# Attention of a macaron layer: the weighted sums of two key tiles done in one place, four buffers of exponentials instead of three, three stacks of queries and keys instead of four

**Trace summary.** How to read it: one execution, slowest core, us unless ns; L and a number is a source line. 1 busy time by engine, 2 the same in 40 slices (tenths; PEclk the granted TensorE clock), 3 DMA queues, 4 the chain that set the end, 5 groups by cost and what they waited for, 6 DMA issues and landing times. The chain is left out here.

```text
span 1832.0 us, 31576 instructions
## 1 busy us (share of the span) xinstructions
PE 1523.9 (83%) x10976; PEld 1106.2 (60%) x10976; DVE 1250.5 (68%) x3664; ACT 636.0 (35%) x1092; POOL 507.1 (28%) x457
## 2 busy tenths in 40 slices
PE   4239999999933889898998889988843799999997
PEld 2238999999933434453445444543332699999997
DVE  6667667777533778778777877776358677676763
ACT  2113333333201155544454445434610333333321
POOL 2023445444341012111211121112100344444443
PEclk9559999999976588998799879986965899999999
DMA  5423443343232243342334233423020243443322
GB/s 184 144 73 82 87 88 74 84 93 69 33 72 60 60 101 77 78 86 86 80 72 81 92 81 68 81 65 69 2 96 22 89 94 89 87 88 75 82 47 29
DMA packets 84990, 142.87 MB, mean 78 GB/s; under 512 B 10816, under 2 KB 69056, under 8 KB 81728
## 3 DMA queue, kind: packets, MB, share of 16 engines
q1 hardware_dynamic: 60096, 106.72, 22.0%
q0 software_dynamic: 24768, 34.62, 11.3%
HBM read 94.64 MB, written 50.59 MB: 79 GB/s over the span
## 5 line engine op out<-in xcount | busy, mean ns | idle before, releaser
L1466 ACT ACTIVATE expo_a<-bankB_a 128x1024 f32<-128x1024 f32 (+3 forms) x384 | 299.2, 811 | 305.9 <-PE bankB_a L1400 303.4
L842 ACT ACTIVATE act_f<-up 128x512 f32<-128x512 f32 x256 | 153.4, 599 | 474.7 <-PE up L777 464.4
L1383 PE MATMUL bankA_a<-sk_a,sq_a 63*128 63x512 f32 (+3 forms) x768 | 252.3, 464 | 62.3 <-DVE first_top_a L1531 20.3
L795 PE MATMUL down<-w_hi,h_hi 128*128 128x256 f32 x1024 | 289.0, 282 | 2.8 <-DVE h_lo L906 2.8
L795 PE MATMUL down<-w_hi,h_lo 128*128 128x256 f32 x1024 | 289.8, 283 | 0.0
L795 PE MATMUL down<-w_lo,h_hi 128*128 128x256 f32 x1024 | 289.6, 283 | 0.0
L1383 PEld LDWEIGHTS bankA_a<-sk_a,sq_a 63*128 63x128 f32 x768 | 120.4, 209 | 248.2 <-DVE first_top_a L1531 103.7
L899 DVE CAST h_hi<-act_f 128x512 fp32r<-128x512 f32 x256 | 112.0, 438 | 221.4 <-ACT act_f L842 211.7
L1308 POOL TENSOR_SCALAR_AFFINE_SELECT expo_a<-expo_a 128x512 f32<-128x512 f32 x128 | 81.4, 638 | 547.0 <-ACT expo_a L1466 547.0
L777 PE MATMUL up<-xs_hi,w_hi 128*128 128x512 f32 x512 | 209.0, 408 | 4.6 <-DVE xs_lo L867 4.6
L795 PEld LDWEIGHTS down<-w_hi,h_hi 128*128 128x128 f32 x1024 | 195.4, 191 | 14.3 <-DVE h_lo L906 4.1
(11 more groups left out here) (172 smaller groups left out, 2325.1 us busy)
## 6 DMA issues: line engine op xcount, KB each, us to landing
w_in<-in_L_ffn_w_dram SPq DMA_DIRECT2D x32, 1024.0 KB, 6.4
sq_a<-q_rows SPq DMA_DIRECT2D x32, 256.0 KB, 5.3
sk_a<-k_rows SPq DMA_DIRECT2D x32, 256.0 KB, 6.9
table<-row_n SPq DMA_DIRECT2D x4, 1056.0 KB, 8.2
table<-row_a SPq DMA_DIRECT2D x4, 1056.0 KB, 4.9
xin<-in_L_attn_x_dram SPq DMA_DIRECT2D x4, 1024.0 KB, 9.6
xin_a<-x SPq DMA_DIRECT2D x4, 1024.0 KB, 6.6
q_rows<-qk_hi_a SPq DMA_DIRECT2D x16, 256.0 KB
```

Source lines behind the costliest of these rows:

```text
L795: last = pe.matmul(down[:, q % 2, 0:C], h[:, b, j, q * P:(q + 1) * P], w[:, eb, j, :], start=(n == 0), stop=(n == len(terms) - 1))
L842: up_ring.emptied(act.activation(act_f[:, j % 2, :], up[:, j % 2, :], ACT.Gelu))
L1383: pe.matmul(bankA[:, k, 0:k1 - k0], sq[rows, g % NS, h % 2, qt * P:(qt + 1) * P], sk[rows, g % NS, h % 2, k0:k1], start=True, stop=True).t ...
L1466: ringB.emptied(act.activation(ex[:, i % NX, p:G:2, 0:HALF - cols(i)], bankB[:, p, :, 0:HALF - cols(i)], ACT.Exp, scale=SCALE))
```

**Old kernel.**

| What | Before |
|---|---|
| device time, median of 3 runs | 1831.35 us |
| device time of the profiled execution | 1833.78 us |
| its span | 1832.0 us |
| TensorE busy (matmuls) | 1523.9 us, 83% |
| VectorE busy | 1250.5 us, 68% |
| ScalarE busy | 636.0 us, 35% |
| GpSimd busy | 507.1 us, 28% |
| in the window 900 to 1000 us: TensorE, VectorE, ScalarE, GpSimd busy | 90.65, 76.00, 51.13, 12.05 us |
| the same window: granted TensorE clock | 0.95 |
| in the window 1000 to 1100 us: TensorE, VectorE busy, clock | 88.37 us, 79.21 us, 0.85 |

**Task.**

```python
def _L0_attn_ref(x, W1, b1, Wp, bp):
    HEAD_NUM = 16
    NEG_BIG = 1000000.0
    ...
    h = x @ W1 + b1
    h = jnp.swapaxes(h.reshape(B, S, H, 3 * d), 1, 2)
    q, k, v = (h[..., :d], h[..., d:2 * d], h[..., 2 * d:])
    w = jnp.einsum('bhqd,bhkd->bhqk', q, k) / dk
    mask = jnp.tril(jnp.ones((S, S), dtype=x.dtype))
    w = jax.nn.softmax(w * mask - (1.0 - mask) * NEG_BIG, axis=-1)
    a = jnp.einsum('bhqk,bhkd->bhqd', w, v)
    a = jnp.swapaxes(a, 1, 2).reshape(B, S, E)
    return a @ Wp + bp
x = x + 0.5 * _L0_ffn_ref(_layernorm(x, axis=-1), L0_ffn_gate_w, L0_ffn_w1, L0_ffn_w2)
x = x + _L0_attn_ref(_layernorm(x, axis=-1), L0_attn_W1, L0_attn_b1, L0_attn_Wp, L0_attn_bp)
x = x + 0.5 * _L0_ffn_ref(_layernorm(x, axis=-1), L0_ffn_gate_w, L0_ffn_w1, L0_ffn_w2)
```

**Change tried.**

`weigh` is no longer yielded once in each set; in every odd set the weighted sums of two sets stand one behind the other, those of set i - 3 and of set i - 2. `NX`, the number of buffers of exponentials, goes from 3 to 4. `NS`, the number of stacks, goes from 4 to 3; as 3 doesn't divide the four groups of a batch, the slot is now counted over all batches (`slot`).

```diff
@@ attention_block
-    NS = 4
-    NX = 3
+    NS = 3
+    NX = 4
     LAG = 2
...
             yield "scores", g, i, 1
-            yield from weighed(g, i - LAG, first)
+            if i % 2:
+                yield from weighed(g, i - LAG - 1, first)
+                yield from weighed(g, i - LAG, first)
             if i == LAG - 1 and not first:
                 yield "sums", g - 1, 1
             if i == HT - 1 + LAG:
...
+        def slot(g, b):
+
+            return nth(g, b) % NS
+
...
-                        g, k = a[0], a[0] % NS
+                        g, k = a[0], slot(a[0], b)
                         A.wait_emptied(sp, ("qk", g, 1))
...
-                        k = g % NS
+                        k = slot(g, b)
...
-                        pe.matmul(bankA[:, k, 0:k1 - k0], sq[rows, g % NS, h % 2, qt * P:(qt + 1) * P],
-                                  sk[rows, g % NS, h % 2, k0:k1], start=True, stop=True).then_inc(A_filled, 1)
+                        pe.matmul(bankA[:, k, 0:k1 - k0], sq[rows, slot(g, b), h % 2, qt * P:(qt + 1) * P],
+                                  sk[rows, slot(g, b), h % 2, k0:k1], start=True, stop=True).then_inc(A_filled, 1)
...
-                            last = pe.matmul(bankB[:, p, x, 0:HALF - cols(i)], sk[rows, g % NS, p, kt * P:(kt + 1) * P],
-                                             sq[rows, g % NS, p, q0:(half + 1) * HALF], start=True, stop=True)
+                            last = pe.matmul(bankB[:, p, x, 0:HALF - cols(i)], sk[rows, slot(g, b), p, kt * P:(kt + 1) * P],
+                                             sq[rows, slot(g, b), p, q0:(half + 1) * HALF], start=True, stop=True)
```

**Effect.** New time over old: 1.0079, so slower.

The changed kernel took 1848.62 us (median of 6 runs, 1842.45 to 1853.57), the kernel before, run beside it, 1832.66 us (1829.33 to 1840.55). The ratio is 1.0079, with a 95% interval of 1.0051 to 1.0106. It is slower, by 16 us.

A forecast was written before the change was run, and what follows sets the result against it. TensorE was taken as nearest to the limit: 1831 us, less 19 for entries, less 5 for waits on exponentials, plus 12 for VectorE running dry, gave about 1819 us, 8 times in 10 between 1798 and 1845.

The forecast's parts named there:

- VectorE runs dry behind two sums: Attention, pairs of sets: VectorE lacks work about half a microsecond, then TensorE waits; a quarter to a third of 96 pairs, 12 us back.
- TensorE is nearest to the limit: Attention from 900 us on: TensorE busy 90.65 of 100 us, VectorE 76.00; all of the entries' 19 us lies on TensorE's path.
- Two sums in a row pay the entry once: TensorE's attention list: 96 costs of going into and out of a weighted sum go, 0.15 to 0.25 us each, say 19 us.
- The wait of a weighted sum for its exponentials: Attention: this wait, 16.7 us in all, shrinks by 5 us, since half of the sums come a set later.
- The fourth buffer and the three stacks move nothing: Attention's buffers of exponentials and stacks of queries and keys: changing their numbers moves no wait that could be seen.
- The other side: Attention: VectorE's dry stretch paid in all 96 pairs, 48 us against 24 gained, 1855 us; slower by over 1% had chance 0.23.

**Why the prediction was wrong.**

The forecast was 1819 us, 12 us faster than before; measured were 1848.6 us against 1832.7 us, 16 us slower and above the end of the stated range, 1845 us.

The main cause of the measured outcome: a set is one step of the attention, a half of the queries with one tile of keys. With two weighted sums in every second set, sets without a sum and sets with two alternate, and they are bound by different engines. In an even set TensorE has little to do and waits for VectorE, whose reductions (0.685 us each with 512 columns) empty the three PSUM banks of the max products; in an odd set TensorE has two sums to do, and VectorE runs out of work. What is lost in the one isn't won back in the other. In the inner sets, TensorE's idle time in even sets went from 30.1 to 62.8 us, and of it the part in front of max products that VectorE ended from 17.9 to 46.8 us; VectorE's idle time in odd sets went from 36.9 to 100.1 us. That VectorE's pace is needed for the loss was shown by making it light: with reductions over a quarter of the columns the changed order took 1761.2 us and the order of before 1769.3 us, where with full reductions it is 1848.6 against 1832.7 us. That the three banks are too few to carry an engine from one kind of set into the other is the reading of these numbers; another number of banks wasn't run.

Point by point:

- *VectorE runs dry behind two sums, half a microsecond in a pair, but only a quarter to a third of the pairs pay: 12 us.* This is the step that failed most. The direction is right and the price too low. In one pair of sets the same stretch of VectorE's instructions took 0.47 us longer, in spite of the 0.14 us saved, so about 0.6 us of loss. Over the whole kernel the loss must have been some 29 us, if the saved entries brought their 13 us (16 + 13, an estimate), or 0.3 us on average over all 96 pairs. The reason given was also too narrow. With the two sums apart in the odd set, so that VectorE gets max products between them, the kernel was as slow (ratio 1.0086, against 1.0079). It isn't the 2.5 us without max products alone, but that one set in two has no sum, in which products can come faster than VectorE reduces them.
- *TensorE is nearest to the limit, so what its list saves is saved.* This premise made the price look small. TensorE was busy for 90.65 of 100 us and VectorE for 76.00, but a busy TensorE isn't one that VectorE doesn't hold up. Two max products start together and take 0.40 us when two banks are free, and 1.09 us, nearly all of it busy, when the second waits for a bank. With the reductions cut to a quarter and nothing else changed, the kernel of before fell from 1827.2 to 1769.3 us. In the loop of the two profiled executions that is 50.7 us, and only 4.1 us of it was idle time of TensorE. Some 25 us of it, by an estimate, went with a higher granted clock, so not all of the 58 us is VectorE's pace itself.
- *Two sums in a row pay the entry once, 0.15 to 0.25 us, 14 to 24 us in all.* The mechanism is right, and the size was just below the range: 0.14 us at 2.4 GHz (two blocks of 512 columns take 1.85 us, two alone 2 x 0.995), so 13 us for 96 entries if all of it were on the path. The 0.22 us of the prediction came from the lengths of the blocks' records (0.64 and 1.06 us), whose ends lie over the next product; from start to next start they are 0.57 and 1.00 us. The kernel didn't get the 13 us as a gain, and no run shows it as one.
- *The wait of a weighted sum for its exponentials, 16.7 us, shrinks by 5 us.* There was next to nothing to gain. The 16.7 us were waits of weight loads that lay beside running products: the products of the sums themselves had stood idle for 1.7 us before (690 to 1400 us), and 0.0 us after. The weight loads' wait even grew, to 26.8 us.

```profile
L1416 PE MATMUL bankO_a<-expo_a,val_a 128*32 128x512 f32 (+3 forms) x1400 | 165.1, 547 | 1.7 <-POOL expo_a L1308 1.5 <-ACT oT_a L1471 0.2
```

```profile
L1422 PE MATMUL bankO_a<-expo_a,val_a 128*32 128x512 f32 (+3 forms) x1408 | 162.2, 587 | 0.0
```

- *The fourth buffer and the three stacks move nothing.* This held to within the noise: with them alone the kernel took 1824.6 against 1827.2 us, ratio 0.9972 (0.9944 to 1.0000).
- *The other side: every pair pays 0.5 us, 48 us in all against 24 gained, 1855 us.* This was the better story, but that it comes out only 6 us above the result is in part luck: both of its terms were too large, by the estimates above some 29 us of loss against 13 gained. It should have been weighed more, since the trace of before showed 86.7 us of waits of weight loads for reductions already, even if such a sum doesn't say what the waits cost.

The granted clock isn't the cause of the difference between the two profiled executions. It was 0.88 over the loop in both, and the time in which TensorE was busy at the 1.2 GHz level was 163.2 us before and 162.9 us after, worked out from the clock's intervals and the products. The time spent at that level altogether rose from 174.3 to 184.4 us, but the added part lay in idle time.

What stays open: moving the max products from the even sets to the odd ones, six against two, should have evened the load and didn't help (1852.3 us with the sums apart, 1875.1 us with them in a row, where the kernel before took 1833.5 us beside them). With the sums apart the weight loads of the scores then waited for ScalarE for 42.0 us, from 22.2, and in the odd sets TensorE stood idle for 33.5 us, from 2.9, but the shares weren't separated. So the alternation of the sets is shown as the cause for the orders tried; a spread of the products that takes the loss away isn't. A deeper ring for the max products, the direct test of three banks, wasn't tried: the kernel's three rings already hold 3 + 4 + 1 banks of 512 float32 columns. The Trainium skill (PSUM — Partial Sum Buffer, Specifications (TRN2)) says that there are eight such banks per partition; no run here shows it.

**What to carry to other kernels.**

Where one engine feeds two others through short rings, in a fixed order, don't add up each engine's work over the whole and take the longest sum; look at short stretches and ask which engine is the longest in each. Here that explains a loss at unchanged work, but moving work by such a sum alone wasn't a repair. Grouping work to save a fixed cost is worth its saving only if the ring can carry the others over the group; price the stretch that has become empty as well as the one that has become full. And before calling an engine the bound from its busy share, look at how long the same pair of instructions takes when nothing holds it (0.40 us here) and when a bank does (1.09 us).

**What the runs showed of the hardware.**

- A block of four products of 32 columns each side by side (512 columns, float32) advances TensorE by 1.00 us at 2.4 GHz when it stands alone; a second one right behind it adds 0.86 us. The entry is 0.14 us, and it is the same with 128 to 512 columns.
- Two products on different halves of the array's rows start within 5 ns of each other and take 0.40 us together (512 columns). When the second waits for a bank they take 1.09 us, and 0.99 us of it counts as busy.
- Shortening VectorE's reductions to a quarter of the columns, with TensorE's work unchanged, took 58 us off a kernel (1827.2 to 1769.3 us) in which VectorE was busy for 68% of the span and TensorE for 83%. Along with it went a higher granted clock: on average 0.896 over the span in 4 runs (0.891 to 0.899), against 0.886 in 19 runs of the kernel before (0.877 to 0.896). Whether the fewer waits brought the higher clock isn't shown.
